# Attention values through moving probabilities, a mask in 32x32 tiles and convolutions of 36 columns, with a new order of each iteration

### What is the reference?

```python
# attention, per sequence (pre-norm Xn, split in 16 heads)
scores = einsum('bhqd,bhkd->bhqk', Q, K) / sqrt(16)
scores = where(causal, scores, -inf)
A  = softmax(scores, axis=-1)
AV = einsum('bhqk,bhkd->bhqd', A, V)          # then merged heads @ Wo + bo
x  = layernorm(x + attention)
# long convolution: products of the context's 8 rows per head, filtered along the length
kv  = einsum('bhil,bhjl->bijhl', ctx, ctx)    # symmetric in i and j
out = causal_convolution(kv, taps[h]) + kv * D[h]
x   = layernorm(x + einsum('bijhl,bhil->bjhl', out, x))
```

### What does the change do?

The probabilities become the moving operand: for each head the values (16, a one and zeros up to 32 columns) are loaded as a stationary 128x32 matrix, and four heads go to four groups of 32 output partitions. The result stands transposed in one PSUM bank; ScalarE copies it out, TensorE transposes it back in four 128x128 pieces, and VectorE normalises from there, in two operations instead of one. The mask is written by sixteen products of 32x32 blocks, from a mask stored in four rolled copies that GpSimd builds at the start. The convolution leaves out 4 of 40 columns; GpSimd copies the doubled half of the last diagonal. The order of the iteration changes on TensorE, ScalarE and VectorE.

```diff
         ones_bf = sb("ones_bf", [P, P], bf16)
-        mask_qk = sb("mask_qk", [P, P], bf16)
         zeros_bf = sb("zeros_bf", [P, P], bf16)
...
         kT_bf = sb("kT_bf", [P, KC, P], bf16)
-        vext = sb("vext", [P, 2, H, DH + 1])
+        vext = sb("vext", [P, 2, H, VW])
         sel_row = sb("sel_row", [P, KC * 2, P], bf16)
         nmT = sb("nmT", [P, P], bf16)
-        spare = sb("spare", [P, RG * KC * P - KC * P - P // 2])
+        mask_roll = sb("mask_roll", [P, RG, P], bf16)
         av = sb("av", [P, D])
...
         V_ps = ps[:, 5, D:2 * D]
-        PV_ps = ps[:, 6, 0:H * (DH + 1)].rearrange("p (h e) -> p h e", h=H)
+        PV_ps = ps[:, 6, :].rearrange("p (r i e) -> p r i e", r=RG, e=VW)
+        pvT = pT[:, 0, :, :, :].rearrange("p t e q -> p (t e q)")
         avT_ps = ps[:, 6, 0:D].rearrange("p (c t) -> p c t", c=KC)
         wo_ps = ps[:, 6, 0:D]
         CW = B * NPR
+        NU = NPR - HD // 2
         conv_ps = ps[:, 7, 0:CW]
...
             link(nc.gpsimd.memset(zeros_bf[:, :], 0.0))
-            nc.gpsimd.affine_select(out=mask_qk[:, :], in_=zeros_bf[:, :], compare_op=ALU.is_ge, fill=MASKED,
-                                    base=0, pattern=[[-1, P]], channel_multiplier=1).then_inc(s["consts_ready"], 1)
+            for r in range(RG):
+                nc.gpsimd.affine_select(out=mask_roll[:, r, :], in_=zeros_bf[:, :], compare_op=ALU.is_ge, fill=MASKED,
+                                        base=-32 * r, pattern=[[-1, P]], channel_multiplier=1
+                                        ).then_inc(s["mask_ready"], 1)
+            pool.wait_ge(s["mask_ready"], RG)
+            for r in range(1, RG):
+                nc.gpsimd.affine_select(out=mask_roll[0:32 * r, r, :], in_=zeros_bf[0:32 * r, :],
+                                        compare_op=ALU.is_ge, fill=MASKED, base=P - 32 * r, pattern=[[-1, P]],
+                                        channel_multiplier=1).then_inc(s["mask_ready"], 1)
             pool.wait_ge(s["identity_ready"], 1)
             nc.gpsimd.tensor_copy(ident_bf[:, :], ident[:, :]).then_inc(s["consts_ready"], 1)
+            nc.gpsimd.memset(vext[:, :, :, DH + 1:VW], 0.0).then_inc(s["ones_column_ready"], 1)
             nc.gpsimd.memset(vext[:, :, :, DH:DH + 1], 1.0).then_inc(s["ones_column_ready"], 1)
...
                     nc.gpsimd.tensor_copy(yv[:, :, :, 0:WR], yv[:, :, :, HD:YW]).then_inc(s["Y_wrapped"], 1)
+                    ym = Y[:, c, 2 * b:2 * b + 2, :, ND - 1, WR:YW].rearrange("p h b i -> p (h b) i")
+                    nc.gpsimd.tensor_copy(ym[:, :, HD // 2:HD], ym[:, :, 0:HD // 2]).then_inc(s["Y_wrapped"], 1)
 
...
                                qT[:, b % 2, :, :, :].rearrange("p c e t -> p (c e t)")).then_inc(s["rounded_ready"], 1)
+
+            def high_cols(b):
                 nc.scalar.copy(kT_hi[:, b % 2, :, :], kT[:, b % 2, :, :]).then_inc(s["kT_hi_ready"], 1)
...
                     act.wait_ge(s["PV_in_psum"], RG * (b - 1) + r + 1)
+                    if r == 0:
+                        act.wait_ge(s["PVq_in_psum"], b)
                 nc.scalar.activation(pT[:, r, :, :, :].rearrange("p t e q -> p (t e q)"), sc_ps[:, r, :], ACT.Exp
                                      ).then_inc(s["exp_ready"], 1)
 
             def max_rows(b):
                 act.wait_ge(s["max_in_psum"], b + 1)
                 nc.scalar.copy(nmT[:, :], nmT_ps).then_inc(s["maxT_ready"], 1)
+
+            def values_out(b):
+                act.wait_ge(s["PV_in_psum"], RG * (b + 1))
+                nc.scalar.copy(pvT, ps[:, 6, :]).then_inc(s["PV_copied"], 1)
 
...
             rounded_cols(0)
+            high_cols(0)
             norm_cols(1)
             act.wait_ge(s["loaded_wv"], 16)
             nc.scalar.copy(wv_hi[:, :, :], w_sb["v"][:, :, :]).then_inc(s["wv_hi_ready"], 1)
             for b in range(B):
                 if b >= 1:
-                    act.wait_ge(s["avT_in_psum"], b)
-                    nc.scalar.copy(avT[:, :, :], avT_ps).then_inc(s["avT_ready"], 1)
                     conv_out(2 * b, 0)
                 if b + 1 < B:
                     k_cols(b + 1)
                 max_rows(b)
                 if b >= 1:
                     conv_out(2 * b, 1)
-                for r in range(RG):
-                    probs(b, r)
+                    act.wait_ge(s["avT_in_psum"], b)
+                    nc.scalar.copy(avT[:, :, :], avT_ps).then_inc(s["avT_ready"], 1)
+                probs(b, 0)
+                probs(b, 1)
+                if b >= 1:
+                    conv_out(2 * b + 1, 0)
+                probs(b, 2)
+                probs(b, 3)
                 if b == 0:
                     conv_out(0, 0)
                     conv_out(0, 1)
-                conv_out(2 * b + 1, 0)
+                    conv_out(1, 0)
+                if b + 1 < B:
+                    rounded_cols(b + 1)
                 conv_out(2 * b + 1, 1)
                 if b + 1 < B:
-                    rounded_cols(b + 1)
+                    high_cols(b + 1)
                 if b + 2 < B:
                     norm_cols(b + 2)
                     norm_high(b + 2)
+                values_out(b)
+
             def cross_query_rows(b):
...
             def attn_norm(b):
-                dve.wait_ge(s["PV_in_psum"], RG * (b + 1))
-                link(V.reciprocal(rsum[:, :], PV_ps[:, :, DH]))
+                dve.wait_ge(s["PVq_in_psum"], b + 1)
+                link(V.reciprocal(rsum[:, :].rearrange("p (r i) -> p r i", r=RG), PV_ps[:, :, :, DH]))
                 if b >= 1:
                     dve.wait_ge(s["avT_in_psum"], b)
-                V.tensor_tensor(av[:, :].rearrange("p (h e) -> p h e", h=H), PV_ps[:, :, 0:DH],
-                                bc(rsum[:, :], 2, DH), ALU.mult).then_inc(s["av_ready"], 1)
+                for t in range(KC):
+                    V.tensor_tensor(av[:, t * P:(t + 1) * P].rearrange("p (r e d) -> p r e d", r=RG, e=2),
+                                    PV_ps[:, :, 2 * t:2 * t + 2, 0:DH],
+                                    bc(rsum[:, :].rearrange("p (r i) -> p r i", r=RG)[:, :, 2 * t:2 * t + 2], 3, DH),
+                                    ALU.mult).then_inc(s["av_ready"], 1)
 
...
             for b in range(B):
-                if b >= 1:
-                    attn_norm(b - 1)
                 for r in range(RG):
                     row_max(b, r)
+                if b >= 1:
+                    attn_norm(b - 1)
+                if b + 1 < B:
+                    q_cols(b + 1)
                 if b == 0:
-                    q_cols(1)
                     dve.wait_ge(s["identity_ready"], 2)
                     skip_weights(0)
                     dve.wait_ge(s["loaded_ctx0"], 16)
                     kv_products(0)
                     dve.wait_ge(s["loaded_x1"], 16)
                     variances(2, B)
-                if b >= 1:
-                    attn_res(b - 1)
                 if b + 1 < B:
                     if b == 1:
                         dve.wait_ge(s["loaded_ctx1"], 16)
                     kv_products(b + 1, (0,))
-                    if b >= 1:
-                        q_cols(b + 1)
-                    kv_products(b + 1, (1,))
+                if b >= 1:
+                    attn_res(b - 1)
                 if b + 2 < B:
                     if b == 0:
                         dve.wait_ge(s["rstd1_ready"], 2)
                     xhat(b + 2)
+                if b + 1 < B:
+                    kv_products(b + 1, (1,))
+                    v_rows(b + 1)
                 if b >= 1:
                     attn_out(b - 1)
                 if b % 2 == 0 and b // 2 + 1 < TG4:
                     skip_weights(b // 2 + 1)
-                if b + 1 < B:
-                    v_rows(b + 1)
 
             def cross_products(b, c):
                 if c == 0:
                     dve.wait_ge(s["queries_ready"], 3 * (b + 1))
                     if b == 0:
-                        dve.wait_ge(s["Y_wrapped"], KC * B)
+                        dve.wait_ge(s["Y_wrapped"], 2 * KC * B)
                     if b >= 2:
...
                     pe.wait_ge(s["exp_ready"], RG * b)
-                for r in range(RG):
-                    M(sc_ps[:, r, :], ident_bf[:, :], bc(mask_qk[:, :], 1, 4), start=True,
-                      stop=False)
+                if b == 0:
+                    pe.wait_ge(s["mask_ready"], 2 * RG - 1)
+                for g in range(RG):
+                    for r in range(RG):
+                        i = (g + r) % RG
+                        rows = slice(32 * i, 32 * i + 32)
+                        M(sc_ps[32 * g:32 * g + 32, r, :].rearrange("p (h k) -> p h k", k=P),
+                          ident_bf[rows, rows], bc(mask_roll[rows, r, :], 1, 4), start=True, stop=False)
                 for t in range(KC):
...
                 if b == 0:
-                    pe.wait_ge(s["ones_column_ready"], 1)
+                    pe.wait_ge(s["ones_column_ready"], 2)
                 if b >= 1:
```

(44 more changed lines are left out.)

### What did one profiled run look like?

How to read it: one execution, slowest core, us unless ns; L and a number is a source line. 1 busy time by engine, 2 the same in 40 slices (tenths; PEclk the granted TensorE clock), 3 DMA queues, 4 the chain that set the end, 5 groups by cost and what they waited for, 6 DMA issues and landing times.

```text
span 272.3 us, 5327 instructions
## 1 busy us (share of the span) xinstructions
PE 254.7 (94%) x2000; PEld 211.3 (78%) x2000; DVE 188.1 (69%) x466; ACT 121.6 (45%) x289; POOL 132.4 (49%) x185
## 2 busy tenths in 40 slices
PE   7689899999999999998869999999999999999992
PEld 2457587878878787857769998988888797999991
DVE  4378573858294929253899974688999986767744
ACT  1442646464646464644615538644367423121100
POOL 4148428181818181728758889511143654533211
PEclk9999999999999999999999999999999999999998
DMA  6993000000000000716000000000000000000001
GB/s 171 388 345 94 0 2 4 0 0 4 2 0 2 0 2 1 261 55 230 0 2 0 2 0 1 2 1 0 0 2 0 1 4 0 9 32 19 22 19 58
DMA packets 9209, 11.82 MB, mean 43 GB/s; under 512 B 864, under 2 KB 8032, under 8 KB 9184
## 3 DMA queue, kind: packets, MB, share of 16 engines
q1 hardware_dynamic: 8896, 11.21, 12.2%
q10 hardware_dynamic: 288, 0.27, 0.7%
HBM read 10.43 MB, written 1.05 MB: 42 GB/s over the span
## 4 chain that ended last, share of the span: by engine, by line
PE 80%; DVE 9%; issue 3%; POOL 3%; ACT 2%; DMA 1%; POOLq 0%; DVEq 0%; ACTq 0%
PE ps L1199 11%; PE ps L1226 11%; PE ps L1106 9%; PE ps L1104 9%; PE ps L1105 9%; PE ps L1303 7%; PE ps L1114 5%; PE ps L1152 3%; PE ps L1213 2%; PE ps L1184 2%; PE ps L1323 1%; PE ps L1350 1%; PE ps L1412 1%; DMA x_sb<-in_x 1%; PE ps L1158 1%
## 5 line engine op out<-in xcount | busy, mean ns | idle before, releaser
L424 POOL TENSOR_SCALAR_AFFINE_SELECT pT<-pT 128x512 f32<-128x512 f32 x32 | 20.4, 675 | 41.6 <-ACT pT L581 41.6
L1199 PEld LDWEIGHTS ps<-vext,pT 128*128 128x128 f32 x256 | 30.6, 192 | 3.8 <-POOL pT L424 2.4
L1226 PE MATMUL ps<-kv,toep 128*128 128x320 f32 x96 | 33.2, 454 | 0.0
L1199 PE MATMUL ps<-vext,pT 128*128 128x17 f32 x256 | 30.6, 261 | 0.4 <-POOL pT L424 0.3
L590 ACT COPY Y<-ps 128x320 f32<-128x320 f32 x32 | 14.5, 454 | 29.8 <-PE ps L1226 29.7
L513 POOL TENSOR_TENSOR hT_lo<-gs,hT_hi 128x512 fp32r<-128x512 f32 x9 | 12.2, 1353 | 30.2 <-ACT hT_hi L695 30.2
L813 DVE TENSOR_REDUCE negmax<-ps 128x4 bf16<-128x512 f32 x32 | 19.9, 684 | 8.1 <-PE ps L1158 8.1
L835 DVE TENSOR_SCALAR x<-res,mv,rstd 128x256 f32<-128x256 f32 x8 | 4.2, 530 | 24.6 <-POOL rstd L407 24.6
L581 ACT ACTIVATE pT<-ps 128x512 f32<-128x512 f32 x32 | 16.5, 603 | 6.2 <-PE ps L1184 6.2
L1226 PEld LDWEIGHTS ps<-kv,toep 128*128 128x128 f32 x96 | 15.7, 190 | 3.8
L690 ACT ACTIVATE gs<-ps 128x512 f32<-128x512 f32 x16 | 9.6, 599 | 19.6 <-PE ps L1106 19.6
(11 more groups left out here) (209 smaller groups left out, 751.2 us busy)
## 6 DMA issues: line engine op xcount, KB each, us to landing
toep<-in_L_xattn_ssm_kernel SPq DMA_DIRECT2D x4, 512.0 KB, 9.4
kk<-in_ctx SPq DMA_DIRECT2D x1, 1152.0 KB, 9.9
gate_sb<-in_L_ffn_gate_w SPq DMA_DIRECT2D x1, 1024.0 KB, 4.9
up_sb<-in_L_ffn_up_w SPq DMA_DIRECT2D x1, 1024.0 KB, 7.1
down_sb<-in_L_ffn_down_w SPq DMA_DIRECT2D x1, 1024.0 KB, 5.6
out<-y_out SPq DMA_DIRECT2D x8, 128.0 KB, 1.7
x_sb<-in_x SPq DMA_DIRECT2D x1, 768.0 KB, 11.3
deT<-in_L_ffn_down_embed SPq DMA_DIRECT2D x1, 512.0 KB, 7.7
```

The lines of the kernel that those rows point to most:

```text
L424: nc.gpsimd.affine_select(out=pT[:, r, :, :, :].rearrange("p t e q -> p (t e) q"), in_=pT[:, r, :, :, :].rearrange("p t e q -> p (t e) q") ...
L1199: last = M(PV_ps[:, h, :], pT[:, r, t, e, :], vext[:, b % 2, h, :], start=True, stop=True)
L1226: last = M(conv_ps, toep[:, h, d * P:(d + 1) * P], kv[:, h // 2 % 2, k, h % 2, :, :, :].rearrange("p b d i -> p (b d i)"), start=(k == 0), ...
```

### What were the times without the change?

| what | value |
|---|---|
| median of three executions | 273.89 us (273.88 to 275.66) |
| the profiled execution | 274.0 us, span 272.3 us |
| TensorE busy (PE) | 254.7 us, 94% of the span |
| VectorE (DVE), ScalarE (ACT), GpSimd (POOL) busy | 188.1, 121.6, 132.4 us |
| share of PE in the chain that ended last | 80% |
| in that chain: convolutions (L1226) | 11% |
| in that chain: probabilities times values (L1199) | 11% |
| in that chain: mask (L1152) | 3% |

### What did the forecast say?

TensorE was taken to bound eight attention iterations of about 13.9 us; its net -2.0 us each, partly lost waiting for ScalarE's values copy, summed with the ends to -6.5 to -7 us: 267.0 us, range 261.5 to 272.5.

### Faster or slower?

Change in run time: -3.6%.

The changed kernel takes 265.0 us (median of four executions) beside 274.67 us for the kernel before: a ratio of 0.9636, 95% interval 0.9574 to 0.9699. On another chip it was 264.16 beside 274.09 us, 0.9615 (0.9573 to 0.9656). The prediction said 267.0 us, 261.5 to 272.5.

A forecast was written before the change was run, and what follows sets the result against it.

The forecast's parts named there:

- The sum: Whole kernel: six iterations 5 us, one some 2, the first about 1, the end costing about 1.5; -6.5 to -7 us.
- forecast 2 less 1.5: Iteration without normalised columns gains some 2 us; after the last, copy and transposes ahead of VectorE's normalisation cost about 1.5.
- The probability products: TensorE, each iteration: 3.62 us become 32 products of 128 columns, eight side-by-side groups of four, 1.78 us (-1.84).
- The middle iterations: Six iterations gain about 0.8 us each, 5 us together: TensorE's net -2.0 us less a wait of about 1.2.
- The mask and the convolution: TensorE, each iteration: mask from 0.86 to 0.22 us (-0.64); convolutions, a tenth less (-0.37).
- ScalarE's tail: ScalarE after the final convolution copy: high parts, normalised columns, rounding, then values copy, about 3 us after that convolution.
- the 1.7 us that TensorE has before it waits: TensorE's work during ScalarE's about 3 us: a transpose, half of the values, the next scores; about 1.7 us.
- The wait for the copy: TensorE waits about 1.2 us per iteration for the values, whose copy stands last on ScalarE.
- The ends: First iteration gains about 1 us; after the last, copy and transposes ahead of VectorE's normalisation cost about 1.5 us.
- the 1.5 us: After the last iteration, copy and transposes stand ahead of VectorE's normalisation and cost about 1.5 us.
- The way to slower: Column blocks do not overlap: 7.1 us replace 3.62, iteration about 3.4 us longer, kernel about 301 us; slower 0.13.

### Why was the prediction right, and where its sum was not?

The time forecast was 267.0 us, 6.9 us less than the 273.9 us of the kernel before; measured were 265.0 us beside 274.67, 9.7 us less. The main cause was the one forecast: the attention iterations were bound by TensorE, which was busy for all of 13.90 us in each, and the change took 2.84 us of TensorE's busy time out of an iteration (11.06 us left; the new order alone took out 0.35 of them). Half of that did not arrive, as forecast, because the new copy of the values stands last on ScalarE: TensorE waits 1.40 us for it, and the iteration takes 12.47 us. With that copy alone moved forward the kernel took 258.2 us, 0.935 of the kernel before instead of 0.964. That shows the wait: of the 9.1 us that TensorE waited in six iterations the iterations got 6.0 us back, and most of the rest passed to VectorE's row maxima.

The sum was too small by about a third. In the profiled executions the first iteration gained 3.0 us (forecast 1), the next six 7.8 us (forecast 5), the last one with the way to the cross stage 0.7 us (forecast 2 less 1.5), and the cross stage lost 1.6 us (forecast nothing): 9.9 us instead of 6.5. That the total came so near the forecast is in part luck: the iterations gained 5.0 us more than forecast, and the unforeseen loss took 1.6 of them.

Step by step:

- **The probability products: mis-sized.** The prediction put eight groups of four at 0.22 us, 1.78 us in all. An iteration has 16 heads and so 16 products, not 32: the profile counts two instructions for each product in fp32, and they were taken for products. Four groups at 0.22 us would be 0.89 us; measured are 0.57 + 0.69 = 1.26 us, instead of 3.62. Eight such products side by side take 0.57 us, where eight plain products of 128 columns take 1.78 us: 3.1 times faster. The Trainium skill, TensorEngine Tiling (Array Packing), section Theoretical Speedup, gives up to 4 times for a dimension of 32 or less; the trace agrees with the bound.
- **The middle iterations: 0.8 us forecast, 1.3 to 1.4 gained in most.** TensorE's work just ahead of the wait only lengthens the wait when it gets shorter; the work before and after that counts. Of it, the first half of the products took 0.57 instead of 0.89 us, and the four transposes back 0.66 instead of at most 0.89.
- **The mask and the convolution: right on TensorE, not on the path alike.** The mask fell from 0.86 to 0.36 or 0.37 us (0.22 forecast), the convolutions by 0.40 us (0.37 forecast). With the plain mask put back alone (265.2 us) the period, mask to mask, stayed at 12.47 us, for it ran inside the time that TensorE waited anyway. With the 40 columns put back alone (266.5 us) it grew by 0.33 us, because the last convolution stands ahead of ScalarE's tail. In the prediction's sum the mask cancels too, without being said: the 1.7 us that TensorE has before it waits hold the short mask, and a longer one would have shortened the wait.
- **The wait for the copy: right.** 1.2 us forecast, 1.40 us measured; ScalarE needed 2.9 us from the end of the last convolution to the end of the copy (3 forecast).
- **The ends.** The first iteration gained 3.0 us, not 1. Of these 1.3 came with the order: with the order alone it took 17.15 instead of 18.44 us, and TensorE's wait of 1.1 us for the rounded queries was gone. From the last mask to VectorE's first cross product 0.68 us were gained, near the 0.5 that the forecast had there, but not by its path: VectorE's normalisation behind the added copy and transposes ended 0.25 us before GpSimd's wrap copies, which released the first cross product, so it did not cost the 1.5 us.
- **What was not forecast.** 1.6 us were lost again where the clock granted fell to 0.51 for the third sequence's sum of the cross stage (4.99 instead of 3.39 us).
- **The way to slower was priced wrong and lay elsewhere.** If column blocks had not overlapped, 16 products of 0.22 us would have cost 3.5 us, as much as before, not 7.1. What does make the kernel slower is the order: with the same three parts in the old order it took 293.6 us, 6.8% more than before, by waits of 3.4 us in an iteration and by a lower clock (0.90). The order alone, without the parts, took 273.7 and 275.0 us, no different from before. The tiled mask alone gained 0.40 us in each iteration in the old order too, so it does not need the new one. What does, by the trace, are the moved probabilities: they shorten TensorE's work but add a round trip through ScalarE and VectorE, and the new order puts other products into that round trip. They were not run alone in the old order.

### What carries over to other kernels?

When work on the limiting engine gets shorter, write down for the engine that is to be next when its last result of the iteration will be ready, and put that result ahead of whatever is needed later: moving one copy on ScalarE, and then a piece of work on VectorE (with some copies on GpSimd), was worth as much again as the whole change (264.2 to 254.8 us; 7.6 us of it in the iterations). A part that brings nothing while a wait hides it may be worth its time once the wait is gone (the tiled mask: 0.7 us over the iterations, then 2.0), so test parts again after each step. And count products, not instructions, before a price is multiplied.

### What did the runs show of the hardware?

- Four products with 32 stationary columns each, over all 128 rows and in fp32, run side by side with different moving data: 0.57 us for eight (0.69 for the other eight of an iteration), against 1.78 us for eight plain ones. That they overlap is read from these times; the lists give a single instruction, whose end is modelled, about as long in both (282 and 278 ns), and no run puts all of them into one group of columns.
- A product of 17 moved columns with a 128x128 stationary matrix in fp32 takes about as long as one of 128 columns: 1.93 and 1.69 us for eight before, 1.78 us for eight of the latter.
- Sixteen 32x32 products of 512 columns took 0.36 us, where four of 128x128 took 0.86 us, 0.215 each: 16 x 0.215 / 0.36 = 9.6 times faster per product. The Trainium skill, TensorE: Matmul & The Clock Gate, Part 3 (Packing small matmuls), gives 10.6 times for sixteen; the trace comes near it.
- The clock granted to TensorE falls to about half (1.2 GHz) in stretches of some microseconds that are not the same in each execution, also with TensorE fully busy by the profile: with the convolutions of 36 columns put alone on the kernel before, TensorE was busy in the profiled execution for 16.27 us of an iteration of 16.29, at a mean clock of 0.81. In the kernel with the parts in the old order it fell behind a stretch in which TensorE was idle for much of 5 us (0.77 us busy of 2.4, then 1.56 of 2.5). In the changed kernel it did not fall behind the 1.40 us waits of the iterations, but for the third sequence's sum of the cross stage, behind 0.19 us busy of 1.20; the kernel before was idle there too (0.66 us busy of 2.70) and kept its clock. Added products in the gaps of the cross stage brought nothing. What brings the fall there stays open.
